# The last slots of an attention and channel mix pipeline: norms applied ahead of the relus, router tokens turned sooner in another bank

## The diff under test

From slot 10 on (TAIL), ScalarE applies the router's norm and the fourth norm ahead of the relus, in that order. TensorE turns the router's tokens right behind the hidden matmuls, into PSUM bank 2 (the values' projections are done with it by then), and the turn for the fourth norm no longer waits until the router's turn has been copied out. Slots 0 to 9 stay as they are.

```diff
+TAIL = MIX3 + GROUPS
...
         def turn_bank(f, g):
-            return PS[:, 0 if f == 1 else g % 2, :]
+            if f == 1:
+                return PS[:, 2 if g + TOKENS >= TAIL else 0, :]
+            return PS[:, g % 2, :]
...
                 pe.wait_ge(sem("e1_out"), g + 1)
-                pe.wait_ge(sem("t3_out"), done(g + TOKENS, APPLY3))
-                pe.wait_ge(sem("t4_out"), done(g + TOKENS, APPLY4))
+                if g + TOKENS >= TAIL:
+                    pe.wait_ge(sem("b_kv"), GROUPS)
+                else:
+                    pe.wait_ge(sem("t3_out"), done(g + TOKENS, APPLY3))
+                    pe.wait_ge(sem("t4_out"), done(g + TOKENS, APPLY4))
...
                     nc.scalar.activation(sg[g % 2], PS[:, 3, :], ACT.Tanh, scale=0.5).then_inc(sem("b_gate"), 1)
+                if i >= TAIL:
+                    if in_slot(i, TOKENS):
+                        act_apply(act, "e1", x, i - TOKENS, 1)
+                    if in_slot(i, APPLY4):
+                        act_apply(act, "n4", r, i - APPLY4, 0)
                 if in_slot(i, HIDDEN):
...
-                if in_slot(i, APPLY4):
+                if in_slot(i, APPLY4) and i < TAIL:
                     act_apply(act, "n4", r, i - APPLY4, 0)
...
-                if in_slot(i, TOKENS):
+                if in_slot(i, TOKENS) and i < TAIL:
                     act_apply(act, "e1", x, i - TOKENS, 1)
...
                 if in_slot(i, HIDDEN):
                     hidden(i)
+                if in_slot(i, TOKENS) and i >= TAIL:
+                    pe_tokens(pe, 1, i - TOKENS)
...
-                    pe.wait_ge(sem("e1_tokT"), done(i - 1, TOKENS))
+                    pe.wait_ge(sem("e1_tokT"), done(min(i, TAIL) - 1, TOKENS))
                     pe_turn_in(pe, "t4", i - APPLY4)
...
-                if in_slot(i, TOKENS):
+                if in_slot(i, TOKENS) and i < TAIL:
                     pe_tokens(pe, 1, i - TOKENS)
```

## What the kernel has to compute

```python
def attn_b(x):                       # the third block
    x = ln(x, ln1_g, ln1_b)
    x = x + time_mix_block(x)        # k, v, r = projections of the mixed x; a scan over time (wkv); Wo
    x = ln(x, ln2_g, ln2_b)
    x = x + channel_mix_block(x)
    return x
def channel_mix_block(x):
    xm = mix(x, time_mix, combined_mix)          # x, its predecessor and its successor in time
    k = square(relu(xm @ Fk.T))                  # 128 -> 512: "hidden"
    return sigmoid(xm @ Fr.T) * (k @ Fv.T)       # 512 -> 128: "value"
def ffn(x):                          # the fourth block
    tokens = layer_norm(x, ln_gamma, ln_beta)
    logits = tokens @ gate_weight.T              # 8 experts
    top1 = argmax(logits); rank = tokens of the same expert ahead of this one
    dispatch[top1, rank] = tokens                # then two matmuls per expert, and back
x = x + attn_b(layernorm(x))
x = x + ffn(layernorm(x))
```

## Where the time went without the edit

| | before |
|---|---|
| time, median of 3 runs (range) | 1246.98 us (1245.37 to 1247.15) |
| the profiled execution's own time | 1247.27 us |
| its span in the profile | 1245.3 us |
| busy: TensorE matmul, VectorE, ScalarE, GpSimd | 963.4, 1022.9, 896.3, 948.7 us |

### Profiler output for the unedited kernel

One profiled execution on the slowest core, in us unless ns is written; L12 is line 12 of the kernel. 1 busy time (PEld: TensorE's weight loads), 2 busy tenths in 40 slices (PEclk: granted clock), 3 DMA queues, 4 the chain that ended last, 5 costly groups with the idle time before them and its releaser, 6 DMA issues.

```text
span 1245.3 us, 17154 instructions
## 1 busy us (share of the span) xinstructions
PE 963.4 (77%) x5961; PEld 731.6 (59%) x5961; DVE 1022.9 (82%) x1350; ACT 896.3 (72%) x1620; POOL 948.7 (76%) x541
## 2 busy tenths in 40 slices
PE   5789999998998998999998876718093578786381
PEld 2366776776776776776776765617091346575371
DVE  6499999999999999999999999988035999843231
ACT  2699999999999999999999987333042566634130
POOL 2299999999999999999999998865743454344553
PEclk9799999999999999999999989855596789878586
DMA  5224424434433333323323324240212000000015
GB/s 158 69 73 134 130 83 129 129 85 128 128 84 96 93 84 98 94 82 99 93 82 99 92 82 122 80 162 23 63 42 78 1 1 1 1 18 18 33 57 149
DMA packets 76565, 101.91 MB, mean 82 GB/s; under 512 B 7256, under 2 KB 40920, under 8 KB 76096
## 3 DMA queue, kind: packets, MB, share of 16 engines
q1 hardware_dynamic: 73408, 94.46, 26.0%
q0 software_dynamic: 3072, 6.36, 1.5%
HBM read 85.49 MB, written 15.30 MB: 81 GB/s over the span
## 4 chain that ended last, share of the span: by engine, by line
DVE 34%; PE 25%; issue 21%; ACT 8%; POOL 7%; DMA 2%; POOLq 0%; DVEq 0%; SPq 0%; ACTq 0%
DVE r L1368 16%; DVE PS L1362 7%; PE PS L688 3%; PE PS L667 3%; PE PS L724 3%; PE PS L424 2%; ACT work L866 2%; POOL dispatched L434 2%; PE PS L413 2%; ACT wo L850 2%; PE PS L1247 2%; POOL wi L1019 2%; ACT rows_out L598 2%; PE PS L1231 2%; PE PS L763 1%
## 5 line engine op out<-in xcount | busy, mean ns | idle before, releaser
L1019 POOL TENSOR_TENSOR wi<-r,work 128x1024 f32<-128x1024 f32 x256 | 600.7, 2364 | 49.9 <-DVE r L1368 49.7
L1368 DVE TENSOR_TENSOR_SCAN r<-wo,PS 128x1024 f32<-128x1024 f32 x256 | 573.3, 2275 | 6.1 <-PE PS L667 1.6
L688 PEld LDWEIGHTS PS<-ident,wi 128*128 128x128 f32 x2048 | 234.2, 141 | 84.6 <-issue 65.8
L688 PE MATMUL PS<-ident,wi 128*128 128x128 f32 x2048 | 270.3, 275 | 4.4 <-POOL wi L1019 2.7
L866 ACT ACTIVATE work<-work,bT 128x256 f32<-128x256 f32 x508 | 215.3, 496 | 0.2
L850 ACT ACTIVATE wo<-work,acols 128x510 f32<-128x510 f32 x256 | 169.2, 711 | 8.0 <-DVE r L1368 5.6
L850 ACT ACTIVATE wo<-x,acols 128x510 f32<-128x510 f32 x256 | 167.6, 711 | 1.6 <-DVE x L1347 1.3
L667 PE MATMUL PS<-ident,work 128*128 128x128 f32 x1016 | 139.1, 281 | 37.3 <-DVE r L1368 36.7
L667 PEld LDWEIGHTS PS<-ident,work 128*128 128x128 f32 x1016 | 114.2, 143 | 55.0 <-DVE r L1368 54.4
L724 PE MATMUL PS<-xT,w_misc 128*128 128x512 f32 x256 | 126.0, 610 | 1.9 <-ACT xT L641 1.7
L434 POOL DMA_INDIRECT dispatched<-rows_out,put_at x64 | 62.0, 969 | 36.6 <-DVE rows_out L521 19.2
(11 more groups left out here) (190 smaller groups left out, 1773.9 us busy)
## 6 DMA issues: line engine op xcount, KB each, us to landing
work<-c_rows SPq DMA_DIRECT2D x256, 256.0 KB, 3.3
x<-x_in SPq DMA_DIRECT2D x8, 512.0 KB, 5.7
combined<-slots SPq DMA_DIRECT2D x4, 1024.0 KB, 6.1
r<-combined SPq DMA_DIRECT2D x8, 512.0 KB, 6.2
dispatched<-slots SPq DMA_DIRECT2D x2, 1040.0 KB, 7.1
work<-dispatched SPq DMA_DIRECT2D x8, 260.0 KB, 3.6
wi<-wi_in SPq DMA_DIRECT2D x1, 2048.0 KB, 8.1
wo<-wo_in SPq DMA_DIRECT2D x1, 2048.0 KB, 12.6
```

The source lines that it names most:

```text
L688: last = nc.tensor.matmul(y4[:, i, h, :], hC[:, s % RING, UT * h + P * i:UT * h + P * i + P], ident[:], start=(n == 0 and i % 2 == 0 and h ...
L1019: nc.gpsimd.tensor_tensor(halves_of(hC[:, s % RING]), halves_of(hs[:, s % RING]), Cs[:, s % C_RING, :].rearrange("p (h t) -> p h t", h=1). ...
L1368: nc.vector.tensor_tensor_scan(hs[:, s % RING, way], dA[:, s % RING, way], flat(X[s % 2])[:, way], 0.0, ALU.mult, ALU.add).then_inc(sem("m ...
```

## Expected

TensorE was taken to set the time in slots 10 to 13; gains of 3.2 (slot 12), 0.8 (11), 0.5 (10) and 0.9 (13) make 5.4 us, rounded to 5: 1242 us, between 1239 and 1245.5.

## Measured

The kernel now needs 1.1% less time.

| | before | after |
|---|---|---|
| time, median | 1246.48 us (1245.37 to 1247.15, 4 runs) | 1233.03 us (1232.7 to 1237.43, 4 runs) |
| ratio, 95% interval | | 0.9892 (0.9872 to 0.9912) |
| the profiled execution's own time, span | 1247.27, 1245.3 us | 1232.7, 1230.7 us |

The time fell by 13.4 us, where 5 were forecast. The page after shows TensorE's busy time at 953.8 us against 963.4, with the same 5961 matmuls; the other engines' busy time changes by 0.1 to 0.2% (VectorE 1021.2, ScalarE 895.1, GpSimd 947.6 us).

What follows compares the result with a forecast made beforehand.

Steps and rivals of the forecast that it cites:

- 5.4 us from the gaps: Slots 10 to 13: sum of the gains from TensorE's waits, 3.2 + 0.8 + 0.5 + 0.9 us, rounded to 5.
- the rows of both levels: Same four transposes at 0.63 and 1.09 us, cited for a possibly lower clock after a 3 us gap inside the hidden matmuls.
- The forecast of 0.8 us for slot 11: Slot 11: TensorE's gaps of 3.41 and 0.67 us go, the relus' delay costs 3.3, leaving 0.8 us.
- its own numbers for slot 12: Slot 12: gaps of 3.41 and 3.22 us go, two sets of applies at 1.63 us delay the relus; net 3.2 us.
- the 0.5 us of slot 10: Slot 10: like slot 11, but shifts wait for the router's choice and VectorE is nearly full; counted 0.5 us.
- the 0.9 us of slot 13: Slot 13: 3.31 us gap goes, relus and square come 1.63 us later, value matmuls wait for the square; 0.9 us left.
- The relus' delay: Relus, and third and fourth hidden matmul behind them, start about two sets of applies later, 2 x 1.63 = 3.3 us.
- The strongest way to the other side: New gap inside hidden matmuls lowers the clock in all four slots, adding 8 us in all: 1250 us; slower: chance 0.08.

## Review

### Why the direction was right and the size was not

**The main cause.** Before the change, slots 10 to 12 went through one chain that alternates between ScalarE and TensorE: hidden matmuls, relus, square, fourth norm's applies, its turn, copy, mix, router's applies, tokens' turn, value matmuls. Putting both sets of applies ahead of the relus takes the turns and the second set out of that chain, and TensorE then works through turns, attention out and counts without a stop. That alone, with TensorE's order and the bank as before, took the time from 1246.37 to 1236.55 us, 9.8 us; with the sooner tokens' turn in its own bank it is 1233.03 us, though the ratios of these two (0.9920 and 0.9892) have intervals that overlap. The stretch from the first hidden matmul of slot 10 to the logits of slot 13 fell from 75.52 to 60.72 us.

| slot | hidden to value: before, after | gain | forecast | value to the next hidden: before, after | gain | forecast |
|---|---|---|---|---|---|---|
| 10 | 12.91, 11.19 us | 1.7 | 0.5 | 7.59, 5.87 us | 1.7 | 0 |
| 11 | 12.38, 8.68 us | 3.7 | 0.8 | 9.46, 7.50 us | 2.0 | 0 |
| 12 | 12.88, 9.07 us | 3.8 | 3.2 | 6.94, 5.87 us | 1.1 | 0 |
| 13 | 7.56, 6.67 us | 0.9 | 0.9 | 5.80, 5.87 us | -0.1 | 0 |

(From the starts of the first hidden and the first value matmul of each slot; slot 13 ends at its logits, and the value part of slot 11 holds logits too.)

**The prediction took TensorE's idle time as all there was to gain, and its busy time as fixed: this is the step that failed.** It forecast 5.4 us from the gaps, and the time in which TensorE is not busy did fall by 5.9 us in these slots, from 18.11 to 12.17. But the busy time fell by another 8.9 us, from 57.41 to 48.55, for the same matmuls: the granted clock rose from 0.75, 0.77 and 0.83 of full speed in slots 10 to 12 to 0.90, 1.00 and 1.00. The value matmuls, with the logits behind them in slot 11, have no gap among them in either trace and give 4.7 of these 8.9 us (the sum of the table's second gain). Before, the engine stood still 3.4 us behind the hidden matmuls of slots 10 and 11, and 3.22 us ahead of the tokens' turn in slot 12. What followed ran at 1.2 GHz, the lower of the clock's two levels, into the value matmuls: in slot 11 the four transposes of a turn took 1.09 us and the first eight value matmuls on the squares 1.91; after, at 2.4 GHz, 0.60 and 1.06 us. The page "TensorE: Matmul & The Clock Gate" of the Trainium skill says in its section "Part 1: The HAM clock gate" that an idle stretch brings the engine to half rate and that this gate knows only the two rates; the turns at 1.09 and 0.60 us agree. Such a stretch did not always do it, though: in slot 12 a turn behind the same 3.41 us of idle took 0.63 us. The prediction had the rows of both levels (0.63 and 1.09 us for the same turns) and used them only to fear a loss.

**In slots 10 and 11 the slow work also hid the wait.** The forecast of 0.8 us for slot 11 rested on a gap of only 0.67 us ahead of the tokens' turn, because the attention out "fills the time between". It filled it because it ran at the lower clock. With the old order and useless matmuls (whose products nobody reads) in TensorE's gaps of slots 10 to 12, so that the clock stayed up, that gap was 1.90 us, and from the first hidden matmul to the tokens' turn it took 11.02 us against 11.47: ScalarE's chain, not TensorE's work, set it.

**The clock alone is not the gain.** That run, with a clock of 0.95 over the four slots against 0.97 after the change, took 1242.97 us, 3.4 us less than before and 9.9 more than the change. So 8.9 us of shorter busy time do not mean that a faster clock by itself gives 8.9 us. In that run's trace TensorE's own work in slots 10 to 12 took 8.8 us less than before and these slots 5.7 us less, so that 3.1 us turned into waits for ScalarE; slot 13 gave back 1.5 us at a clock of 0.88. The two act together: with the new order TensorE's work is on the chain, and its clock counts.

**What was right.** The idle time fell slot by slot much as forecast, by 0.8, 1.4, 2.8 and 0.9 us where 0.5, 0.8, 3.2 and 0.9 stood. That is luck in part: the forecast gave no sum for the 0.5 us of slot 10 and the 0.9 us of slot 13, and its own numbers for slot 12 (3.41 + 3.22 - 2 x 1.63) make 3.4 us, not 3.2. The relus' delay was forecast at 3.3 us; the hidden stage grew by 2.8 us in slot 11 and 3.3 in slot 12 (by 4.3 in slot 10, where its second half ran at the lower clock). Slot 13's 0.9 us came as forecast, with the value matmuls waiting for the squares and not for the turn; they waited so in slot 12 too, 0.53 us. The strongest way to the other side, that the new gap inside the hidden matmuls lowers the clock in all four slots, happened in slot 10 alone: its third and fourth hidden matmul took 3.02 us, those of slots 11 to 13 1.98. With ScalarE's new order alone it happened in slots 10, 11 and 12 (3.61, 3.54 and 3.06 us), and that kernel was still 9.8 us faster.

**The fourth norm's applies alone are not enough.** With them alone ahead of the relus the kernel took 1243.57 us (ratio 0.9986, 0.9968 to 1.0004, so not clear of no change). In the trace of one of its fastest executions slots 10 and 11 gained 7 us, and slots 12 and 13, with the router's applies still between the relus and the tokens' turn, gave back 2.5 at clocks of 0.83 and 0.79. The router's applies alone were not tried.

### What to carry to other kernels

Before pricing a removed gap of TensorE, compare the duration of the same matmul before and behind it: if it doubles, the gap has a second price in the work behind it, and the idle time read there can be too short, since the slow work may fill part of the wait (0.67 us here, 1.90 at the higher clock). When two engines take turns, add up the whole chain through both of them, with each engine's work at the clock that it will have, instead of one engine's idle time. A faster clock pays only where that engine's work is on the chain: of 8.8 us of shorter work, 3.1 were lost to waits in the old order; filling the gaps with useless matmuls gave 3.4 us here, taking the gaps' cause away 13.4.

### What was not expected of the hardware

A gap's length alone did not decide the clock. Before, the four transposes of a turn behind 3.41 us of idle took 1.09 us in slot 11 and 0.63 in slot 12; the turn behind 3.31 us in slot 13 took 0.66 us, and with useless matmuls in the slots ahead, behind the same 3.31 us, 1.12 us. So a slot that an edit did not touch lost 1.5 us, and 2.7 in the run with the fourth norm's applies alone.

GpSimd's square and VectorE's multiply of 128x1024 were slower where they overlapped. The timeline of slot 10, the kernel before:

```profile
1078.85 2.30 DVE L1453 TENSOR_TENSOR_SCAN work<-w_misc,work 128x1028 f32<-128x1028 f32 x1
...
1079.38 3.46 POOL L1052 TENSOR_TENSOR work<-work 128x1024 f32<-128x1024 f32 x1 [4.95 <-ACT work L1145]
...
1081.19 2.73 DVE L1455 SCALAR_TENSOR_TENSOR work<-work,small 128x1024 f32<-128x1024 f32 x1
```

and the kernel after, where the later relus have moved the square behind the multiply:

```profile
1080.84 1.28 DVE L1470 SCALAR_TENSOR_TENSOR work<-work,small 128x1024 f32<-128x1024 f32 x1
...
1082.12 1.89 POOL L1060 TENSOR_TENSOR work<-work 128x1024 f32<-128x1024 f32 x1 [8.04 <-ACT work L1158]
```

Each of the two was longer by about the time for which it ran beside the one that had started before it: the square by 1.57 us, beside the scan for 1.77 us; the multiply by 1.45 us, beside the square for 1.65 us. The scan, which started first, took 2.30 us in both kernels. With the old order and useless matmuls on TensorE the square and the multiply took 3.46 and 2.73 us again, with ScalarE's new order alone 1.89 and 1.28. VectorE's busy time in slot 10 fell from 18.25 to 16.25 us; 1.45 us of that are the multiply, and some 0.6 us are four short instructions that now fall behind the end of the slot. The slot is now 17.06 us long. Whether the slower multiply would have held it up was not tried.
